# A causal attention stage with its values products cut in halves, a third probabilities buffer, another order on TensorE and bulk transfers begun elsewhere

**Profiler page.** One profiled execution on the slowest core, in us unless ns is written; L12 is line 12 of the kernel. 1 busy time (PEld: TensorE's weight loads), 2 busy tenths in 40 slices (PEclk: granted clock), 3 DMA queues, 4 the chain that ended last, 5 costly groups with the idle time before them and its releaser, 6 DMA issues. The chain is left out here.

```text
span 1177.9 us, 18330 instructions
## 1 busy us (share of the span) xinstructions
PE 1009.3 (86%) x6327; PEld 523.2 (44%) x6327; DVE 808.1 (69%) x1504; ACT 510.3 (43%) x1048; POOL 432.2 (37%) x506
## 2 busy tenths in 40 slices
PE   5587899999999999879868976899994996799993
PEld 3232322322222332456645424566662664566662
DVE  6886989999889780288987976533337786733335
ACT  5344577588777677532113102133334431133333
POOL 3320110011011111137862871266652785156661
PEclk9598999999999899979979997999996997899997
DMA  6753500000000000242100201011112210111114
GB/s 127 173 97 55 108 2 2 1 2 2 1 1 2 2 2 2 95 125 70 52 1 10 80 18 36 14 43 42 44 36 81 63 36 1 36 39 41 43 41 122
DMA packets 50207, 51.50 MB, mean 44 GB/s; under 512 B 7668, under 2 KB 39804, under 8 KB 50108
## 3 DMA queue, kind: packets, MB, share of 16 engines
q1 hardware_dynamic: 45128, 40.11, 13.7%
q0 software_dynamic: 4992, 10.23, 3.2%
HBM read 33.22 MB, written 16.91 MB: 43 GB/s over the span
## 5 line engine op out<-in xcount | busy, mean ns | idle before, releaser
L731 DVE TENSOR_REDUCE mpart<-ps 128x2 f32<-128x1024 f32 (+3 forms) x320 | 324.7, 1061 | 48.0 <-PE ps L782 30.6
L859 ACT ACTIVATE arena<-ps 128x512 f32<-128x512 f32 (+3 forms) x640 | 291.7, 542 | 133.1 <-PE ps L799 132.6
L799 PE MATMUL ps<-arena 51*128 51x512 bf16 (+3 forms) x640 | 175.6, 357 | 13.2 <-DMA arena<-mrow 5.8
L813 PE MATMUL ps<-arena,w 128*32 128x512 f32 (+3 forms) x1280 | 154.2, 554 | 2.7 <-ACT arena L859 2.2
L782 PE MATMUL ps<-arena 51*128 51x512 bf16 (+3 forms) x640 | 141.7, 361 | 13.2 <-DVE mpart L731 5.8
L701 POOL TENSOR_SCALAR_AFFINE_SELECT arena<-arena 128x512 f32<-128x512 f32 x64 | 40.8, 637 | 300.1 <-ACT arena L859 230.1
L1697 ACT ACTIVATE arena<-ps 128x512 f32<-128x512 f32 x78 | 46.6, 598 | 214.7 <-PE ps L1763 200.2
L1104 POOL TENSOR_TENSOR arena<-arena 128x512 f32<-128x512 f32 x96 | 121.1, 1274 | 42.4 <-DVE arena L1156 42.1
L799 PEld LDWEIGHTS ps<-arena 51*128 51x128 bf16 x640 | 49.3, 94 | 167.5 <-ACT arena L859 131.1
L1156 DVE TENSOR_TENSOR_SCAN arena<-ps,arena 128x512 f32<-128x512 f32 x96 | 118.3, 1253 | 0.4 <-POOL arena L1109 0.4
L1607 DVE COPY arena<-ps 128x128 f32<-128x128 f32 x78 | 22.8, 292 | 135.8 <-PE ps L1753 96.9
(11 more groups left out here) (267 smaller groups left out, 1479.4 us busy)
## 6 DMA issues: line engine op xcount, KB each, us to landing
w<-in_w SPq DMA_DIRECT2D x2, 2048.0 KB, 10.9
arena<-results SPq DMA_DIRECT2D x16, 256.0 KB, 5.0
arena<-q_stack SPq DMA_DIRECT2D x8, 384.0 KB
arena<-k_stack SPq DMA_DIRECT2D x8, 384.0 KB
arena<-g_v SPq DMA_DIRECT2D x9, 256.0 KB, 3.9
arena<-r_v SPq DMA_DIRECT2D x9, 256.0 KB, 3.6
arena<-l_v SPq DMA_DIRECT2D x9, 256.0 KB, 3.6
tokens<-arena SPq DMA_DIRECT2D x8, 256.0 KB, 2.4
```

The source lines that it names most:

```text
L731: nc.vector.tensor_reduce(out=mpart[:, 2 * pl:2 * pl + 2, t, kc], in_=ps[:, bank:bank + 2, 0:width], axis=AX.X, op=ALU.max).then_inc(ring_ ...
L799: nc.tensor.matmul(ps[:, n % ST, off:CH], rows(Ks, j % 2, 2 * g + j // 2, kt * P, (kt + 1) * P), rows(Qs, j % 2, 2 * g + j // 2, c * CH + ...
L813: ins = nc.tensor.matmul(ps[32 * j:32 * j + 32, O, off:CH], vg[kt // (NT // 2)][:, kt % (NT // 2), g * GH + j, :], probs[:, u % 2, j, off: ...
L859: nc.scalar.activation(probs[:, n % 2, j[0], off:CH], ps[:, (GH * n + j[0]) % ST, off:CH], ACT.Exp, scale=float(HD) ** -0.5).then_inc(exp_ ...
```

**Old kernel.**

| | before |
|---|---|
| device time, median of 3 runs (lowest to highest) | 1174.83 us (1173.61 to 1175.95) |
| span of the profiled execution | 1177.9 us |
| TensorE busy over the span | 1009.3 us (86%) |
| VectorE busy over the span | 808.1 us (69%) |
| ScalarE busy over the span | 510.3 us (43%) |
| GpSimd busy over the span | 432.2 us (37%) |

**Computes.**

```python
qkv = jnp.einsum('bsd,de->bse', x, W_qkv)      # x is the layer's normalised input
q, k, v = jnp.split(qkv, 3, axis=-1)
q = _layernorm(q, q_scale)
k = _layernorm(k, k_scale)
...
scores = jnp.einsum('bshd,bthd->bhst', q / jnp.sqrt(Hd), k)
scores = jnp.where(future[None, None, :, :], jnp.finfo(scores.dtype).min, scores)
attn = jax.nn.softmax(scores, axis=-1)
ctx = jnp.einsum('bhst,bthd->bshd', attn, v)
out = jnp.einsum('bsd,de->bse', ctx.reshape(B, S, D), W_out)
```

**Change tried.**

- A values group of 512 columns is now two list entries of 256 columns, between which the scheduler may put other products. Shorter groups, on the diagonal, stay whole.
- The exponentials go round three buffers in place of two; the third is `xT`, free in this stage. The list may run the scores up to three units ahead of the values.
- The scheduler has other durations, priorities and thresholds, and assumes when each chunk is there (0, 8, 36 and 70 us).
- Stores of chunk 2 are issued by ScalarE at the start of the stage; before, SyncE issued them after step 1, with the wait for them and the read back. Now SyncE begins the read of chunk 2 after step 1, the store of chunk 3 after step 2, its read after step 3; before, both of chunk 3 came after step 3.

```diff
-        def attention_order(STEPS, UNIT, u0, MAXIMA, m0):
-
+        def attention_order(STEPS, UNIT, u0, MAXIMA, m0, ST, PB, HALVES):
 
             NS, NU, NM = len(STEPS), len(UNIT), len(MAXIMA)
-            LATENCY, SWITCH, MASK, FILL = 0.17, 0.06, 0.12, 320
+            FOLLOW, SETTLE, SWITCH, FILL = 0.052, 0.17, 0.1, 320
+            EARLY_MAX, EARLY_SCORES, LATE_VALUES, WORTH_FILLING = 1.1, 1.62, 0.85, 0.25
+            CHUNK_HERE = (0.0, 8.0, 36.0, 70.0)
             plan = []
-            pe, dve, act, slots = 0.0, 0.0, 0.0, 0
+            pe, dve, act, pool, slots = 0.0, 0.0, 0.0, 0.0, 0
             row, slot, whole = [0.0, 0.0], [0.0, 0.0], False
-            given, su, sj, pv, tm, tv = 0, 0, 0, 0, 0, 0
-            exp_end, pv_end, split_end, set_end, o_end = [], [], [], [], []
+            given, su, sj, pv, ph, tm, tv = 0, 0, 0, 0, 0, 0, 0
+            exp_end, pv_end, split_end, set_end, o_end, cut_end = [], [], [], [], [], {}
 
...
                 if tv < len(o_end):
-                    can["turn values"] = (max(free, o_end[tv]), pe + 1.0)
-                if su < NU and UNIT[su][0] < len(set_end) and su - pv < 2:
+                    can["turn values"] = (max(free, o_end[tv]), pe - 5.0)
+                if su < NU and UNIT[su][0] < len(set_end) and su - pv < PB:
                     n = GH * su + sj
-                    can["scores"] = (max(set_end[UNIT[su][0]], exp_end[n - 3] + 0.06 if n >= 3 else 0.0), act - 0.87)
+                    at = exp_end[n - ST] + FOLLOW if n >= ST else 0.0
+                    if UNIT[su][1] == 0:
+                        at = max(at, set_end[UNIT[su][0]] + 0.5 * sj)
+                    can["scores"] = (at, act - EARLY_SCORES)
                 if pv < NU and len(exp_end) >= GH * (pv + 1) and tv >= UNIT[pv][0] - 1:
                     k = UNIT[pv][0]
-                    at = exp_end[GH * pv + GH - 1] + (1.0 if UNIT[pv][1] >= STEPS[k][1] * TPC else 0.06)
+                    at = exp_end[GH * pv + GH - 1] + FOLLOW
+                    if pv in cut_end:
+                        at = max(at, cut_end[pv] + 0.06)
                     if pv == u0[k] and k >= 1:
                         at = max(at, o_end[k - 1])
-                    can["values"] = (at, act + 0.52 * (GH * (pv + 2) - len(exp_end)) - 1.2)
+                    can["values"] = (at, act + 0.478 * (GH * (pv + 2) - len(exp_end)) + LATE_VALUES)
                 ready = [w for w in can if can[w][0] <= pe]
                 what = min(ready, key=lambda w: can[w][1]) if ready else min(can, key=lambda w: can[w])
 
                 n = GH * su + sj
-                bank_free = n < GH * NU and (n < 3 or exp_end[n - 3] + 0.06 <= pe) if n < 3 or len(exp_end) > n - 3 else False
-                while can[what][0] - pe > 0.25 and (free <= pe or bank_free):
+                bank_free = n < GH * NU and (n < ST or len(exp_end) > n - ST and exp_end[n - ST] + 0.06 <= pe)
...
                 if what == "values":
                     k, _, off = UNIT[pv]
-                    pe += (CH - off) / 470 + 0.02
-                    pv_end.append(pe + 0.2)
-                    plan.append((what, pv))
-                    pv += 1
-                    if pv == u0[k + 1]:
-                        act = max(act, pe + LATENCY) + 0.5
-                        o_end.append(act + 0.06)
+                    parts = HALVES[off]
+                    a, z = parts[ph]
+                    pe += 0.05 + (z - a) * 0.00164
+                    plan.append((what, pv, ph))
+                    ph += 1
+                    if ph == len(parts):
+                        pv_end.append(pe + 0.17)
+                        pv, ph = pv + 1, 0
+                        if pv == u0[k + 1]:
+                            act = max(act, pe + 0.2) + 0.5
+                            o_end.append(act + 0.15)
...
-            probs = arena[:, at:at + 2 * GH * CH].rearrange("p (b j q) -> p b j q", b=2, j=GH)
+            probs = [arena[:, at + b * GH * CH:at + (b + 1) * GH * CH] for b in (0, 1)] + [xT[:]]
+            probs = [b.rearrange("p (j q) -> p j q", j=GH) for b in probs]
...
-                PLAN = attention_order(STEPS, UNIT, u0, MAXIMA, m0)
+                ST, O, RB, PB = 3, 3, 4, len(probs)
+                HALVES = {0: [(0, CH // 2), (CH // 2, CH)], P: [(P, CH)], 2 * P: [(2 * P, CH)], 3 * P: [(3 * P, CH)]}
...
-                            if k in (1, 3):
-                                c = (k + 3) // 2
+                            if k in (1, 2, 3):
                                 for j in range(GH):
                                     sp.wait_ge(max_set[j], 16 * (k + 1))
-                                store(sp, c)
-                                stack(sp, c)
+                            if k == 1:
+                                stack(sp, 2)
+                            if k == 2:
+                                store(sp, 3)
+                            if k == 3:
+                                stack(sp, 3)
...
-                        def values(u):
+                        def values(u, h):
 
                             k, kt, off = UNIT[u]
                             g, c = STEPS[k]
-                            pe.wait_ge(exp_done, GH * (u + 1))
-                            if u in CUT:
-                                pe.wait_ge(future_cut, CUT.index(u) + 1)
-                            if kt == 0 and k >= 1:
-                                pe.wait_ge(o_out, k)
+                            a, z = HALVES[off][h]
+                            if h == 0:
+                                pe.wait_ge(exp_done, GH * (u + 1))
+                                if u in CUT:
+                                    pe.wait_ge(future_cut, CUT.index(u) + 1)
+                                if kt == 0 and k >= 1:
+                                    pe.wait_ge(o_out, k)
                             for j in range(GH):
-                                ins = nc.tensor.matmul(ps[32 * j:32 * j + 32, O, off:CH], vg[kt // (NT // 2)][:, kt % (NT // 2), g * GH + j, :],
-                                                       probs[:, u % 2, j, off:CH], start=kt == 0, stop=u + 1 == u0[k + 1])
-                            ins.then_inc(pv_done, 1)
+                                ins = nc.tensor.matmul(ps[32 * j:32 * j + 32, O, a:z], vg[kt // (NT // 2)][:, kt % (NT // 2), g * GH + j, :],
+                                                       probs[u % PB][:, j, a:z], start=kt == 0 and h == 0, stop=u + 1 == u0[k + 1])
+                            if z == CH:
+                                ins.then_inc(pv_done, 1)
 
...
+                        store(act, 2)
                         for what, n, *j in PLAN:
                             if what == "scores":
                                 k, kt, off = UNIT[n]
-                                if n >= 2 and j[0] == 0:
-                                    act.wait_ge(pv_done, n - 1)
+                                if n >= PB and j[0] == 0:
+                                    act.wait_ge(pv_done, n - PB + 1)
                                 act.wait_ge(st_ready, GH * n + j[0] + 1)
-                                nc.scalar.activation(probs[:, n % 2, j[0], off:CH], ps[:, (GH * n + j[0]) % ST, off:CH],
+                                nc.scalar.activation(probs[n % PB][:, j[0], off:CH], ps[:, (GH * n + j[0]) % ST, off:CH],
                                                      ACT.Exp, scale=float(HD) ** -0.5).then_inc(exp_done, 1)
                             if what == "values":
-                                k = UNIT[n][0]
-                                if n + 1 == u0[k + 1]:
+                                k, _, off = UNIT[n]
+                                if n + 1 == u0[k + 1] and j[0] + 1 == len(HALVES[off]):
                                     act.wait_ge(pv_done, n + 1)
```

More of the change, by code:

```diff
@@ L224, in product @@
                 start = max(pe, row[side])
-                pe = start + 0.01
-                row[side] = start + columns / 2400 + 0.005 + MASK * diagonal
+                pe = start + 0.004
+                row[side] = start + columns / 2400 + 0.0025 + 0.077 * diagonal
+                return row[side] + SETTLE
             while pv < NU or tv < NS:
@@ L231, in attention_order @@
                 if given < NM and MAXIMA[given][0] <= tm + 1:
-                    can["max"] = (free, dve - 0.62)
+                    can["max"] = (max(free, CHUNK_HERE[STEPS[MAXIMA[given][0]][1]]), dve - EARLY_MAX)
                 if tm < len(split_end):
@@ L249, in attention_order @@
                 n = GH * su + sj
-                bank_free = n < GH * NU and (n < 3 or exp_end[n - 3] + 0.06 <= pe) if n < 3 or len(exp_end) > n - 3 else False
-                while can[what][0] - pe > 0.25 and (free <= pe or bank_free):
+                bank_free = n < GH * NU and (n < ST or len(exp_end) > n - ST and exp_end[n - ST] + 0.06 <= pe)
+                while can[what][0] - pe > WORTH_FILLING and (free <= pe or bank_free):
                     if not whole:
```

(43 more changed lines are left out.)

**Effect.** Run time went down by 3.0%.

| | before | after |
|---|---|---|
| device time, median of 4 runs (lowest to highest) | 1174.39 us (1173.61 to 1175.95) | 1139.91 us (1137.17 to 1140.66) |
| ratio to before, 95% interval | | 0.9703 (0.9687 to 0.9718) |
| span of the profiled execution | 1177.9 us | 1138.6 us |
| start of the last copy of finished values (the last use of ScalarE in the attention's list) | 489.3 us | 452.3 us |

The kernel is 34.5 us faster. The two profiled executions differ by 39.3 us, and 37.0 us of that is there when the last copy of finished values starts, so the gain was made inside the attention. The medians lie 34.5 us apart: the profiled execution of the kernel before was a long one, so differences between the two profiles run some 5 us high.

The account below looks back on a forecast made before the run. The prediction took VectorE's row maxima to bound the scheduled attention. Its terms, 5 us for the start plus 7 us for short waits less 1 us for splitting, gave 11 us: 1174.8 - 11 = 1164 us, range 1154 to 1174.

Parts of the forecast that it names:

- VectorE's row maxima set the pace: Scheduled part of the attention: VectorE's 221 full reductions, 262.7 us of 376, were taken to bound it.
- While maxima follow each other without a gap neither the third buffer nor the halves can gain anything: Attention: VectorE does the same 320 reductions, so only its idle time behind TensorE, 43.4 us, can be removed.
- The sum's term of 7 us for halves, due times and durations: Short VectorE waits at step boundaries and behind values groups, 37.5 us: a fifth, 7 us, should go.
- The term of 5 us for the start: Attention's start: 5 us back once ScalarE issues chunk 2's store early and the transfer of maxima no longer waits.
- The forecast's strongest case against the change: Chunk 2's store delays the second step pair some 5 us, early scores lengthen VectorE's waits: 1180 us; slower's chance 0.12.
- The 1 us put on the overhead of splitting: TensorE in the attention: splitting adds weight loads and instructions, partly covered by slack under a 1.2 us reduction; costs 1 us.

**Why the prediction was wrong.**

The forecast was 1164 us, in a range of 1154 to 1174, faster. The kernel took 1139.9 us: the side was right, the size was a third of the true one.

- **"VectorE's row maxima set the pace" failed.** The main cause of the 34.5 us is TensorE's new beat: in the middle of the attention a unit of four exponentials takes 2.22 us in place of 2.39 us, and TensorE's cycle paced both ScalarE and VectorE. In the last six of the 16 steps of the kernel before the maxima did not bind at all: they were ready 18 to 41 us before the step's exponentials began. VectorE's closing reduction of the maxima starts at 439.8 us, but the last copy of finished values at 489.3 us, and for some 49 us at the end the work is exponentials, values and their finish. Of the 37.0 us by which the profiled attention ended sooner, 27.5 us came in the last eight steps (some 7 us of them at most from TensorE's clock, of which 0.97 was granted there before and 1.00 after). The stretch from which the sum was made ended at 436 us and hid this tail. ScalarE's wait for scores fell by 55.6 us, five times as much as VectorE's for its products; its 105.2 us ahead of full exponentials had been read and set aside, when it was the wait to shorten.
- **"While maxima follow each other without a gap neither the third buffer nor the halves can gain anything" failed.** In the first eight steps VectorE was near its limit, but not at it. A reduction's record lasts 1.22 us, but the next starts before it ends: at best full reductions start 1.13 us apart, two in 2.26 us, while in the kernel before two took 2.39 us, TensorE's cycle, with pauses too short to show in the rows. With halves and third buffer taken out of the new kernel, these eight steps alone took 10.3 us longer. The Trainium skill, page "Perfetto Trace Analysis", section "Optimizing Scalar/DVE Operations", says of profiled latency that "the write-acknowledgement half overlaps with the next instruction"; the trace agrees in that the starts are 0.09 us closer than the records are long.
- **The sum's term of 7 us for halves, due times and durations was mis-sized.** It was a fifth, without a row behind that share, of VectorE's short waits. What these parts bring is about 28 us (34.5 less the 5.9 of the transfers), and it needs three of them at once. With the third buffer taken out the kernel took 1163.8 us, with whole values groups 1162.6, with the list made by the old scheduler 1170.5, against 1139.9 with all. The new scheduler alone, without any of the rest, took 1174.5 us, no gain at all. With all but the halves and the third buffer it took 1167.6, so these two together are worth 27.7 us (25.8 by the ratios to the kernel before on the same chip), and singly 3.8 and 5.0 us (1.4 and 2.5 by the ratios, little or nothing above the noise). Halves let scores reach ScalarE in the middle of a values group, but with two buffers the first scores of the unit after next must wait for both halves, and with the old durations and priorities the list places one lone product between them.
- **The term of 5 us for the start held.** With the old transfers put back the kernel took 1145.8 us, 5.9 more; beside the new order alone the new transfers brought 6.9 us. TensorE's wait of 5.5 us for the transfer of maxima became 0.7 us. The forecast's strongest case against the change was that the early store of chunk 2 collides with the read of chunk 1 and delays the maxima. Something like it is in the rows: from 60 to 80 us VectorE works 13.0 us with the new transfers and 15.6 with the old ones, but it is made up for by 120 us (49.6 against 46.0 us of work from 60 to 120 us). The DMA share of 0.82 that was read for 80 to 120 us holds for 80 to 100 us alone; from 100 to 120 us it was 0.01.
- **The 1 us put on the overhead of splitting was too small as work, and more than paid for.** A values group costs TensorE 1.00 us whole and 2 x 0.57 us in halves, 0.14 us more for each of the 112 units of full width, an estimate of 16 us. It was paid out of a denser order: the four scores products and four products for maxima of a unit took 1.39 us before, 0.31 us of it for one lone scores product, and 1.08 us after, two of each kind together in 0.54 us, twice. The Trainium skill, page "TensorEngine Tiling (Array Packing)", section "Key Properties", says that tiles of the array work in parallel and that a change of tiling mode drains the engine. The pairs in the trace agree with the first, as a row of two scores products is 0.39 us long, no longer than one; the 0.14 us a unit fit the second, but no run here parts the drain from the halves' other overhead.

What stays open is which of the scheduler's new numbers matters; durations, due times and priorities were only changed back together. It is also open how far VectorE now binds the first eight steps; two full reductions need 2.26 us and a unit on TensorE 2.22 us, which is too close to tell.

**What to carry to other kernels.**

Follow the chain to its last instruction before an engine is called the bound, and look past the stretch in which that engine is busy; a tail that another engine works off is the place to gain. Measure an engine's limit by the distance of starts, not by the length of records. When a producer serves two consumers in a fixed order, a shorter piece, one more buffer and the order's durations can be worth little one by one and much together (here the halves or the third buffer alone a few us beside the new order, the new order alone nothing, and all three about 28 us): test them together before any is dropped.

**What the runs showed that was not expected.**

- Two buffers with halves, three buffers with whole groups, the old scheduler with both and the new one with neither all fall into nearly the same cycle in their timelines, 2.39 to 2.43 us a unit, in which ScalarE as a rule waits 0.32 to 0.36 us for scores. The gain did not come by degrees.
- TensorE was busy for 38.1 to 39.1 of 40 us in the kernel before (220 to 300 us) and for 39.7 to 39.8 after, although it makes 8% more exponentials (213 from 220 to 340 us against 197). Its busy share did not tell that there was room.
